# Rotated key and query tiles placed by direct transfers between SBUF partitions

### What is the reference?

```python
def apply_axial_rope(x, pos):
    ...
    xr = x.reshape(b, n, h, p, half, 2)
    x1, x2 = (xr[..., 0], xr[..., 1])
    out = jnp.stack([x1 * cos - x2 * sin, x1 * sin + x2 * cos], axis=-1)
    return out.reshape(b, n, h, d)
```

### What does the change do?

The DRAM buffer is gone. Each rotated tile is placed by 12 transfers from SBUF to SBUF, one for each of 4 head groups and 3 stacked parts, 32 partitions by 512 elements (64 KB) each. A tile from 4 on may be written to its slot once all keys (t = 4, 5) or all queries (t = 6, 7) of the first half have landed; before, once the store of tile t - 4 had. The counts that GpSimd and ScalarE wait for follow (24 transfers of 16 each for the keys or queries of one half).

```diff
-                def write(t):
-                    sp.wait_ge(rp_lo, 8 * a + t + 1)
-                    sp.dma_start(turned[t], f32(rot[:, t % 4])).then_inc(rp_wr[t % 2], 16)
-
-                def read(t):
+                def place(t):
                     u, j = t // 4, t % 4
                     dst, arrived, m = (K_all, Q_all)[j // 2], (k_in, q_in)[j // 2], j % 2
-                    sp.wait_ge(rp_wr[t % 2], 16 * (4 * a + t // 2 + 1))
-                    for s, part in enumerate((0, 0, 1) if j < 2 else (0, 1, 0)):
-                        sp.dma_start(dst[32 * s:32 * s + 32, GL * m:GL * m + GL, half(u)],
-                                     turned[t, :, part, :].rearrange("(g r) t -> r g t", g=GL)
-                                     ).then_inc(arrived[u], 16)
-
-                write(0)
-                for t in range(1, 8):
-                    write(t)
-                    read(t - 1)
-                read(7)
+                    sp.wait_ge(rp_lo, 8 * a + t + 1)
+                    for g in range(GL):
+                        for s, part in enumerate((0, 0, 1) if j < 2 else (0, 1, 0)):
+                            sp.dma_start(dst[32 * s:32 * s + 32, GL * m + g, half(u)],
+                                         f32(rot[32 * g:32 * g + 32, t % 4, part, :])).then_inc(arrived[u], 16)
+
+                for t in range(8):
+                    place(t)
...
                 for side, arrived in ((k_side, k_in), (q_side, q_in)):
-                    pool.wait_ge(arrived[0], 96 * (a + 1))
+                    pool.wait_ge(arrived[0], 384 * (a + 1))
...
                     act.wait_ge(rp_add, 8 * a + t + 1)
                     if t >= 4:
-                        act.wait_ge(rp_wr[t % 2], 16 * (4 * a + t // 2 - 1))
+                        act.wait_ge((k_in, q_in)[t % 4 // 2][0], 384 * (a + 1))
                     act.activation(rot[:, t % 4, 0, :], rot_a[:, t % 2, :], ACT.Copy).then_inc(rp_hi, 1)
...
-                act.wait_ge(k_in[0], 96 * (a + 1))
-                act.wait_ge(q_in[0], 96 * (a + 1))
+                act.wait_ge(k_in[0], 384 * (a + 1))
+                act.wait_ge(q_in[0], 384 * (a + 1))
                 fixed(0, 0)
                 fixed(0, 1)
                 batch(0, True, False)
```

More of the change, by code:

```diff
@@ L87, in build @@
         cw_tab = {f: nc.dram_tensor(f"cw_tab{f}", [E, T], F32, kind="Internal").ap() for f in (0, 3)}
-        turned = nc.dram_tensor("turned", [8, P, 2, H], F32, kind="Internal").ap()
         X = sb("X", [P, KC, T])
@@ L224, in build @@
             sem(n) for n in ("rp_mm", "rp_mul", "rp_add", "rp_hi", "rp_lo"))
-        rp_wr, k_in, q_in = ([sem(f"{n}{i}") for i in range(2)] for n in ("rp_wr", "k_in", "q_in"))
+        k_in, q_in = ([sem(f"{n}{i}") for i in range(2)] for n in ("k_in", "q_in"))
         km, qm, fix, v_fx, lg_mm, lt_mm, at_mx, at_exp, at_av = (
@@ L494, in rope @@
                         for arrived in (k_in, q_in):
-                            pool.wait_ge(arrived[1], 96 * (a + 1))
+                            pool.wait_ge(arrived[1], 384 * (a + 1))
                     with pool.Fori(*((1, B // 2), (B // 2, B))[u]) as b:
@@ L723, in rope @@
                     if u == 1:
-                        act.wait_ge(k_in[1], 96 * (a + 1))
-                        act.wait_ge(q_in[1], 96 * (a + 1))
+                        act.wait_ge(k_in[1], 384 * (a + 1))
+                        act.wait_ge(q_in[1], 384 * (a + 1))
                     with act.Fori(*((1, B // 2 - 1), (B // 2 - 1, B - 1))[u]) as b:
```

### Where does the old version spend its time?

How to read it: one execution, slowest core, us unless ns; L and a number is a source line. 1 busy time by engine, 2 the same in 40 slices (tenths; PEclk the granted TensorE clock), 3 DMA queues, 4 the chain that set the end, 5 groups by cost and what they waited for, 6 DMA issues and landing times.

```text
span 1445.9 us, 19845 instructions
## 1 busy us (share of the span) xinstructions
PE 1195.5 (83%) x6852; PEld 944.7 (65%) x6852; DVE 794.5 (55%) x1192; ACT 602.8 (42%) x1019; POOL 759.7 (53%) x453
## 2 busy tenths in 40 slices
PE   3699968999779999836777699889779978599998
PEld 2477746777567878725555577678557755377776
DVE  6635455332358878888997545442745557133333
ACT  3368633333244443312222478443257833133332
POOL 0678425665425354435772778222278815366564
PEclk8879989999979999967887789989869989799999
DMA  3820014444301101000001900011280010344443
GB/s 104 235 57 0 0 58 111 103 108 106 100 20 52 38 29 40 0 33 1 1 0 49 242 1 0 14 49 58 82 210 0 0 47 27 92 112 108 106 113 83
DMA packets 43026, 93.53 MB, mean 65 GB/s; under 512 B 7221, under 2 KB 14389, under 8 KB 42597
## 3 DMA queue, kind: packets, MB, share of 16 engines
q1 hardware_dynamic: 42981, 92.96, 24.1%
HBM read 78.95 MB, written 15.24 MB: 65 GB/s over the span
## 4 chain that ended last, share of the span: by engine, by line
PE 58%; DVE 24%; issue 6%; DMA 6%; ACT 3%; POOL 2%; SPq 1%; POOLq 0%; DVEq 0%; ACTq 0%
PE PS L316 13%; PE PS L317 12%; PE PS L318 12%; PE PS L976 4%; PE PS L996 4%; PE PS L1012 4%; PE PS L989 3%; PE PS L1208 2%; DVE h_tok L1307 2%; PE PS L1023 2%; DVE AF L301 2%; DVE st L1296 2%; DMA AF<-turned 1%; DMA AF<-cw_rows 1%; DVE AF L295 1%
## 5 line engine op out<-in xcount | busy, mean ns | idle before, releaser
L316 PE MATMUL PS<-h_hi_t,AR 128*128 128x512 f32 x624 | 260.7, 418 | 82.3 <-POOL AR L508 42.8
L482 POOL TENSOR_TENSOR AR<-AF,col 96x2048 fp32r<-96x2048 f32 (+1 forms) x96 | 264.2, 2770 | 50.1 <-PE PS L996 46.2
L317 PE MATMUL PS<-h_lo_t,AR 128*128 128x512 f32 x624 | 256.8, 412 | 0.0
L318 PE MATMUL PS<-h_hi_t,AR 128*128 128x512 f32 x624 | 256.4, 411 | 0.0
L515 POOL TENSOR_TENSOR AF<-AF 128x512 f32<-128x512 f32 x90 | 153.3, 1703 | 192.6 <-DVE AF L1488 170.9
L1488 DVE TENSOR_TENSOR AF<-AF,PS 128x512 f32<-128x512 f32 x122 | 83.7, 686 | 284.8 <-ACT AF L761 284.1
L508 POOL TENSOR_TENSOR AR<-AF,AR 128x256 fp32r<-128x256 f32 (+1 forms) x122 | 140.9, 1157 | 154.5 <-ACT AR L750 131.6
L316 PEld LDWEIGHTS PS<-h_hi_t,AR 128*128 128x128 f32 x624 | 123.3, 198 | 121.9 <-issue 57.3
L1395 DVE TENSOR_REDUCE AR<-PS 128x8 fp32r<-128x1024 f32 x96 | 117.6, 1225 | 123.5 <-PE PS L976 118.7
L761 ACT ACTIVATE AF<-PS 128x512 f32<-128x512 f32 x122 | 72.5, 594 | 204.7 <-PE PS L318 204.7
L316 PE MATMUL PS<-AR 128*128 128x512 f32 x308 | 126.4, 410 | 22.0 <-DVE AR L1503 11.7
(11 more groups left out here) (168 smaller groups left out, 2000.1 us busy)
## 6 DMA issues: line engine op xcount, KB each, us to landing
AF<-cw_rows SPq DMA_DIRECT2D x45, 512.0 KB
AF<-turned SPq DMA_DIRECT2D x72, 256.0 KB, 6.1
AF<-in_ffn_w SPq DMA_DIRECT2D x53, 256.0 KB, 6.7
turned<-AF SPq DMA_DIRECT2D x24, 512.0 KB, 6.4
AF<-in_ffn_w SPq DMA_DIRECT2D x53, 128.0 KB, 2.1
AF<-in_gqa_w SPq DMA_DIRECT2D x8, 640.0 KB, 5.1
AF<-in_rope_w SPq DMA_DIRECT2D x3, 1152.0 KB, 5.1
AF<-in_ffn_w SPq DMA_DIRECT2D x8, 384.0 KB, 3.1
```

The lines of the kernel that those rows point to most:

```text
L316: pe.matmul(dst, wh, mh, start=start and i == 0, stop=False)
L317: pe.matmul(dst, wh, ml, start=False, stop=False)
L318: last = pe.matmul(dst, wl, mh, start=False, stop=stop and i == len(sides) - 1)
L482: pool.tensor_tensor(dst[c][0:96, :, j:4], src[0:96, GL * c:GL * c + GL, bass.ds(b * S, S)].unsqueeze(2).to_broadcast(shape), col[0:96, 2 ...
```

### What were the times without the change?

| | |
|---|---|
| time, median of 3 runs | 1463.6 us (1454.72 to 1464.15) |
| profiled execution: its own time, its span | 1447.71 us, 1445.9 us |
| TensorE busy | 1195.5 us (83%) |
| VectorE, GpSimd, ScalarE busy | 794.5, 759.7, 602.8 us |
| hardware-driven DMA queue | 42981 packets, 92.96 MB, 24.1% of 16 engines |
| 20 us before the first attention (46 to 66 us) | TensorE busy 11.66 us, DMA share 0.95, 253 GB/s |
| 33 us before the second (782 to 815 us) | TensorE busy 22.23 us, DMA share 0.71, 200 GB/s |

### Faster or slower?

Slower: a run takes 1.4% more time than it did.

Beside the kernel before on the first chip the changed kernel took 1479.4 us, median of 3 runs (1478.64 to 1479.6), against 1463.6 us: a ratio of 1.0139, 95% interval 1.0079 to 1.0199. It is slower, by less than 2%. Run again beside the experiments it took 1486.9 us against 1458.5 us, ratio 1.0199 (1.009 to 1.0308); one of these four runs, 1520.39 us at a mean granted clock of 0.868, is a slow one and counts in the median but not in the ratio. The time of the kernel before moves by 20 us from run to run (1447.5 to 1468.39 in the second set), so the traces say more than the medians. The profiled execution went from 1447.71 us to 1478.64 us.

What follows compares the result with a forecast made beforehand. SyncE's 48 issues were to set the pace in each rope phase: 810.6 (landed) + 1.3 + 2.0 + 2.5 = 816.4 against 816.99, 0.6 us a phase, 2 us in all; predicted 1463 us, range 1449 to 1482.

Steps and rivals of the forecast that it cites:

- landing: Each rope phase, after the last of 48 issues: 2 us until the transfer has landed, 808.6 to 810.6.
- about 0.43 us each: SyncE's issues in each rope phase: about 0.43 us per transfer, 20.6 us for the 48 of the first half.
- forecast stretch of 28.4 us: Second rope phase: from the first issue at 788.01 to the first score matmul, put at 816.4 against 816.99 before.
- copies held back: After the queries land: ScalarE's copies for tiles 6 and 7, 1.3 us, and four value copies, 2.0 us.
- operands: End of each rope phase's chain: 2.5 us from landing to the first score matmul, counted after the held-back copies.
- 2 us of gain: Three rope phases together: first score matmul 0.6 us earlier a phase, 2 us in all.
- at 0.35 us an issue: Favourable case for SyncE's issues: a gain of 4 us a phase, kernel at 1451 us; faster by over 1% had chance 0.13.
- strongest contrary case: SyncE's issues at 0.64 us: 48 take 30.7 us, 9.5 us later a phase, about 1492 us.
- The rival: Slot wait of tiles 6 and 7: copies of 1.3 and 2.0 us fall behind the queries' landing; no separate chance given.

### Why was the prediction wrong?

The measured outcome: the kernel is slower, with a ratio of 1.0139 (medians 1479.4 and 1463.6 us), and of 1.0199 in a second comparison, where the interval reaches from 1.009 to 1.0308. The prediction said 1463 us, no change. The time lay inside its range of 1449 to 1482 us, but the kernel got slower by more than 1%, and that was given a chance of 0.23.

**The main cause** is the time that SyncE takes to issue the direct transfers, one after another. 48 of them must be issued before the first half of keys and queries is complete, and they took 0.63 us each, 30 us, in each of three rope phases. From the first transfer to the first score matmul it was 37.8 us, before 29.0 us from the first store; over three phases 28.2 us more. With the same bytes in half as many transfers, each moving two tiles, and every wait for landing kept, an issue cost the same and the kernel took 1457.4 us against 1454.9 us of the kernel before. With twelve of the 48 issued from ScalarE's queue instead, the stretch fell by 4.6 to 7.3 us a phase, where 7.6 us less issuing on SyncE had been expected.

**Step by step.** That the chain runs through the placing of keys and queries in each rope phase was right, and so was what the change does to it: the store goes, issues come in its place. That SyncE, and not the DMA engines, would set the pace was right: their busy share in the stretch fell from 0.88 to 0.44.

**The step that failed** is the size of one term, "about 0.43 us each" for an issue, 20.6 us for 48. It was read from three back-to-back reads that have DRAM as source and 256 KB each (1.25 us for three). Measured: 0.59 us and 0.04 us between two, 30.12 us until the last one begins. That is 9.5 us a phase, and the forecast stretch of 28.4 us missed the measured 37.8 by 9.4. All other terms held: landing 1.98 us for 2 us, copies held back 3.2 us for 3.3 us, operands 2.5 us for 2.5 us. Two sums of the prediction are slightly off. Its 2 us of gain give 1461.6 us, not 1463. And at 0.35 us an issue SyncE would have had to wait about 1 us for tile 2 (rotated at 797.47), so that case gains 3.3 us a phase and not 4.

One row of the kernel before had the right price. Its only transfers that were small, many and in a row had SBUF as source too: eight of 8 KB in 5.09 us, 0.64 us each. The prediction used them only for its strongest contrary case. But no row settled it: the stores also had SBUF as source and took 0.39 us each, so part of that match is luck. That case, 0.64 us an issue, is the one that came: its 9.5 us a phase, 28.5 us in all, are the 28.2 us of the traces. Its 1492 us are above the 1479.4 us measured since it added them to the median of 1463.6 us; added to the 1447.71 us of the profiled execution they give 1476.2 us, against 1478.64 us in the profile after. The runs of the kernel before reach from 1447.5 to 1468.4 us, with mean clocks of 0.906 and 0.898 at these two ends.

**Where the 0.63 us come from.** With the DRAM buffer kept and each tile read back by twelve transfers of the same shape, an issue took 0.42 us (0.46 with the gap); read straight from SBUF, 0.59 us (0.63). With 128 KB in place of 64 KB from SBUF it took 0.60 us. So for this transfer the price rose by 0.17 us with the source and hardly changed with the size. The source alone doesn't set it: stores from SBUF to DRAM (512 KB) took 0.39 to 0.42 us, and loads from DRAM that repeat each row (512 KB) 0.64 us. What does set it isn't shown: rows, partitions and bytes were alike in the two kernels with small transfers, and what the issuing engine does in the time no trace tells. The kernel with small reads took 1466.9 us against 1454.9 us, 12 us more than before, with stretches 3 to 5 us longer a phase: the number of transfers alone makes the kernel slower.

**The rival** was that the later tiles now wait for the landed queries, which puts ScalarE's last copies behind the landing. With a fifth slot that takes this wait away the stretch went from 37.8 to 34.8 us: it is real, 3.1 us a phase, and a third of the loss, but with it gone the stretch was still 5.8 us over the old one. Its size had been forecast right. That kernel as a whole was no faster (1487.3 us), at a lower granted clock.

The Trainium skill, in "DMA: Bandwidth & Descriptors", section "Rules for kernel authors", says that spreading DMAs over several issuing engines gains no bandwidth and only saves sequencer issue time. The traces agree: issue time was what bound here, and a second queue gave 4.6 to 7.3 us a phase. The same page, "Issuing engines are not separate DMA queues", calls that time usually small relative to the transfer itself. Here each was a third of it, 0.63 us against 1.98 us to landing, and a row of 48 added up to 30 us.

### What carries over to other kernels?

Count the transfers that one queue has to issue before the wait ends, times the issue interval of the most similar row (same source and destination memory, like access pattern and number in a row), and set that against the time of the bytes. Where no row has all of these, carry the lowest and the highest interval through the sum; here 48 at 0.63 us cost more than a round trip through DRAM with 4 transfers a tile. A hop through DRAM of 5.4 us is cheap when it lets a rearrangement be done in 3 transfers in place of 12. If tiles have to be placed directly, let one transfer move two or more of them: an issue of 128 KB cost the same 0.6 us as one of 64 KB. Here that only brought the kernel back to where it was (1457.4 us against 1454.9 us).

### What did the runs show of the hardware that was not expected?

- An issue from SyncE takes 0.42 us for 64 KB from DRAM to 32 partitions and 0.59 us for the same from SBUF; ScalarE's queue takes 0.61 us for the latter. Stores of 512 KB from SBUF to DRAM take 0.39 to 0.42 us, and loads of 512 KB from DRAM with each row repeated 0.64 us.
- VectorE's low part of a tile (128x512, two SBUF operands) takes 0.68 us alone and about 2 to 4 us when GpSimd makes its score operands beside it: 6.35 us for two in the kernel with two tiles a transfer, 7.95 us with tile 2 on ScalarE's queue, 3.93 us for one in the kernel before. In the changed kernel two low parts took 4.06 us beside two shorter GpSimd instructions (96x1024 in place of 96x2048, 4.19 us for both). The Trainium skill, "GPSIMD Engine Reference", section "Key points", says that GpSimd shares its SBUF interfaces with VectorE and contends with VectorE instructions that have two SBUF inputs. The trace agrees with it. With two tiles a transfer this is the term that ended last in all three phases, with tile 2 on ScalarE's queue in one of them.
- The granted clock of TensorE falls to 0.50 (1.2 GHz) in the idle time ahead of each attention and stays there for the first 21 to 23 us of it, whether the idle time is short (two tiles a transfer) or long (the changed kernel, idle 17.7 us before the first score). So the longer idle time cost nothing by the clock: the attentions took 117.7 to 118.3 us in both. But in the second profile of the kernel before one attention stayed at 0.50 for some 33 us and took 4.3 us more, and with a fifth slot for rotated tiles one stayed there for some 54 us and took 13.3 us more, with the same instructions. TensorE was busy there for 18.53 of the first 20 us and 30.00 of the next 30. What let the clock stay low isn't known. It may be behind the spread of 20 us between runs of one kernel, which was not tested.
